# Last mixture stage: each token through its two chosen experts by sorted tiles of 256 instead of through all 14; GpSimd copies of the cross stage in eight pieces

### What does this kernel compute?

```python
def _L1_ffn_ref(h, gate_w, w1, b1, w2, b2):        # the last mixture stage
    B, S, D, E, F = (2, 256, 256, 14, 512)
    Bb, Ss, Dd = h.shape                           # here 8, 256, 256
    x = h.reshape(Bb * Ss, Dd)
    logits = x @ gate_w.T
    probs = jax.nn.softmax(logits, axis=-1)
    top2_p, top2_i = jax.lax.top_k(probs, 2)
    w = top2_p / jnp.maximum(top2_p.sum(-1, keepdims=True), 1e-10)
    hh = jnp.einsum('nd,edf->nef', x, w1) + b1
    hh = jax.nn.gelu(hh, approximate=False)
    all_out = jnp.einsum('nef,efd->ned', hh, w2) + b2
    n = jnp.arange(x.shape[0])
    out0 = all_out[n, top2_i[:, 0]]
    out1 = all_out[n, top2_i[:, 1]]
    moe_out = w[:, 0:1] * out0 + w[:, 1:2] * out1
    result = jnp.clip(x + moe_out, -100.0, 100.0).reshape(Bb, Ss, Dd)
    return result
...
    x = _layernorm(x + _L0_attn_ref(...), axis=-1)
    x = _layernorm(x + _L0_xattn_ref(ctx_1024, ctx_1024, x, ...), axis=-1)   # "cross"
    x = _layernorm(x + _L0_ffn_ref(x, ...), axis=-1)   # first mixture, 8 experts
    x = _layernorm(x + _L1_attn_ref(x, ...), axis=-1)
    x = _layernorm(x + _L1_xattn_ref(x, ctx_1024, ...), axis=-1)   # 4 decoder layers
    x = _layernorm(x + _L1_ffn_ref(x, L1_ffn_gate_w, L1_ffn_w1, L1_ffn_b1, L1_ffn_w2, L1_ffn_b2), axis=-1)
    return x
```

### What does the change do?

The last mixture stage is written anew. After routing, VectorE and two matmuls count how many tokens chose each expert, and give each (token, choice) pair a place in a list that is sorted by expert, with every expert's part rounded up to tiles of 256; there are always 30 tiles (4096/256 + 14). GpSimd scatters each token's row twice into `sorted_rows` in memory by 32 indexed DMAs. All experts' weights (28 loads of 512 KB) stay in SBUF, unsplit. Each tile then loads its 256 rows, TensorE turns them, ScalarE and VectorE split them and that expert's weights, picked with an expert number read from SBUF into a register, and the tile goes up, through Gelu, and down; its result is copied by ScalarE and stored to memory. After all tiles GpSimd fetches two result rows per token by 32 indexed DMAs, and VectorE mixes them into `acc`. Since padding rows of `sorted_rows` are read too, the first mixture stage writes 15 blocks of zeros (512 KB each) over it. In the cross stage GpSimd's copy and subtraction of 2048 columns become eight of 256 columns each. New small constants and scratch tiles are left out of the diff below.

```diff
@@ -1404,10 +1405,15 @@
                     alone(pool, *raw_in[n].at(16, i), started)
                     if before:
                         alone(pool, *split_out[n].at(0, i), started)
-                    pool.tensor_copy(high[n][:], raw[n][:]).then_inc(high_done[n].sem, 1)
+                    pieces = [slice(c, c + IMAGE // PIECES) for c in range(0, IMAGE, IMAGE // PIECES)]
+                    for part in pieces:
+                        last = pool.tensor_copy(high[n][:, part], raw[n][:, part])
+                    last.then_inc(high_done[n].sem, 1)
                     alone(pool, *high_done[n].at(1, i), started)
-                    pool.tensor_tensor(low[n][:], raw[n][:], high[n][:].bitcast(F32), ALU.subtract).then_inc(
-                        low_done[n].sem, 1)
+                    for part in pieces:
+                        last = pool.tensor_tensor(low[n][:, part], raw[n][:, part], high[n][:, part].bitcast(F32),
+                                                  ALU.subtract)
+                    last.then_inc(low_done[n].sem, 1)
                     alone(pool, *low_done[n].at(1, i), started)
                     for source, target in zip((high[n], low[n]), place(n, i)[1:]):
                         pool.dma_start(target, source[:].bitcast(F32)).then_inc(split_out[n].sem, 16)
@@ -1716,6 +1724,9 @@
                 sp.dma_start(sb3[:], w["sb3"].rearrange("(a h) -> a h", a=1)).then_inc(const_in.sem, 16)
                 sp.wait_ge(*zeroed.at(1))
                 sp.dma_start(rows[IDX:IDX + 1, :], zero_row[:]).then_inc(rows_out.sem, 16)
+                blank = clear.rearrange("(i p a) d -> i p (a d)", p=P, a=4)
+                for n in range(blank.shape[0]):
+                    sp.dma_start(blank[n], zeros[:]).then_inc(cleared.sem, 16)
                 sp.wait_ge(*sel_done.at(4 * SLOTS))
                 sp.wait_ge(*mixed.at(1))
+TT = 256
+TILES = TOK * 2 // TT + E14
+STEPS_T = TOK // TT
+def moe14_stage(nc, x_in, sorted_rows, w, out):
     xin_c = x_in.rearrange("(c t p) d -> c p t d", p=P, t=CT)
-    w1_e = w["w1"].rearrange("e (k p) f -> e p k f", p=P)
-    w2_e = w["w2"].rearrange("e (k p) d -> e p k d", p=P)
+    results = nc.dram_tensor("expert_results", (TILES * TT, D), F32, kind="Internal").ap()
+    tile_in = sorted_rows.rearrange("(i t p) d -> i p t d", p=P, t=TT // P)
+    tile_out = results.rearrange("(i t p) d -> i p t d", p=P, t=TT // P)
+    HT = TT // P
+    SL = range(2)
...
+        xTs = [hid[:].rearrange("p f c -> p (f c)").rearrange("p (k c) -> p k c", k=DT),
+               ys[:].rearrange("p s t d -> p (s t d)").rearrange("p (k c) -> p k c", k=DT)]
+        wT = hid[0:E14].rearrange("e f c -> e (f c)").rearrange("e (n c) -> e n c", n=2)
+        through_flat = wt[:].rearrange("p t e -> p (t e)")
+        through = through_flat.rearrange("p (e t) -> p e t", e=E14)
+        placing_e = placing[:].rearrange("p (e t) -> p e t", e=E14)
+        place = placing[:].rearrange("p (e t) -> p t e", e=E14)
+        larger = best_i[:].rearrange("p t k -> p (t k)")[:, 0:E14 * STEPS_T].bitcast(F32).rearrange(
+            "p (e t) -> p e t", e=E14)
+        spare = y[1].rearrange("p t d -> p (t d)")
+        best_f = spare[:, 0:NT * 8].rearrange("p (t k) -> p t k", k=8)
+        mask2 = spare[:, NT * 8:NT * (8 + E14)].rearrange("p (t e) -> p t e", e=E14)
+        ended = y[0].rearrange("p t d -> p (t d)")[:, 0:TILES * E14].rearrange("p (i e) -> p i e", e=E14)
         psT = m.ps("psT", [P, DT, CH])
+        psB = m.ps("psB", [P, CT, D])
         psL = m.ps("psL", [P, 512])
         psW = m.ps("psW", [P, 512])
-        psB = m.ps("psB", [P, CT, D])
+        psU = [[psL, psW], [m.ps("psU0", [P, 512]), m.ps("psU1", [P, 512])]]
...
+        rank = psL[:, 0:NT * E14].rearrange("p (t e) -> p t e", e=E14)
+        count = psW[:, 0:NT * E14].rearrange("p (t e) -> p e t", e=E14)
+        turn_x = [psT[:, s, :].rearrange("p (k c) -> p k c", k=DT) for s in SL]
+        down_bank = [psB[:, 2 * s:2 * s + 2, :] for s in SL]
+        back = w1_all[:].rearrange("p e n -> p (e n)")[:, 0:2 * NT * D].rearrange("p (t k d) -> p t k d", k=2, d=D)
+                for e in range(E14):
+                    sp.dma_start(w1_all[:, e].rearrange("p (k f) -> p k f", k=DT),
+                                 w["w1"][e].rearrange("(k p) f -> p k f", p=P)).then_inc(experts_in.sem, 16)
+                    sp.dma_start(w2_all[:, e].rearrange("p (k d) -> p k d", k=FT),
+                                 w["w2"][e].rearrange("(k p) d -> p k d", p=P)).then_inc(experts_in.sem, 16)
+                sp.wait_ge(*scattered.at(16 * 2 * NT))
+                for i in range(TILES + 2):
+                    if i < TILES:
+                        s = i % 2
+                        if i >= 2:
+                            sp.wait_ge(*rows_turned.at(i - 1))
+                        sp.dma_start(xr[s][:], tile_in[i]).then_inc(rows_loaded[s].sem, 16)
+                    if i >= 2:
+                        s = (i - 2) % 2
+                        sp.wait_ge(*y_kept.at(i - 1))
+                        sp.dma_start(tile_out[i - 2], y[s]).then_inc(y_out[s].sem, 16)
+            @block.gpsimd
+            def _(pool):
+                pool.wait_ge(*placed.at(1))
+                for t in range(NT):
+                    pool.wait_ge(*x_loaded[t // CT].at(16))
+                    for k in range(2):
+                        pool.indirect_dma_start(sorted_rows, bass.IndirectOffsetOnAxis(ap=pos_i[:, k, t:t + 1], axis=0),
+                                                acc[:, t, :], None).then_inc(scattered.sem, 16)
+                for s in SL:
+                    pool.wait_ge(*y_out[s].at(16 * TILES // 2))
+                for t in range(NT):
+                    for k in range(2):
+                        pool.indirect_dma_start(back[:, t, k, :], None, results, bass.IndirectOffsetOnAxis(
+                            ap=pos_i[:, k, t:t + 1], axis=0)).then_inc(fetched[t // CT].sem, 16)
...
+                pe.wait_ge(*chosen.at(1))
+                flat = mask[:].rearrange("p t e -> p (t e)")
+                pe.matmul(psL[:, 0:NT * E14], before[:], flat, start=True, stop=True)
+                pe.matmul(psW[:, 0:NT * E14], ones[:], flat, start=True, stop=True).then_inc(counted.sem, 1)
...
+                def turn_rows(i):
+                    s = i % 2
+                    pe.wait_ge(*rows_loaded[s].at(16 * (i // 2 + 1)))
+                    if i >= 2:
+                        pe.wait_ge(*nT_kept.at(i - 1))
+                    for k in range(DT):
+                        for t in range(HT):
+                            last = pe.transpose(turn_x[s][:, k, t * P:(t + 1) * P], xr[s][:, t, k * P:(k + 1) * P], ident[:])
+                    last.then_inc(rows_turned.sem, 1)
+                def up_rows(i):
+                    s = i % 2
+                    pe.wait_ge(*nT_kept.at(i + 1))
+                    pe.wait_ge(*w1_kept.at(i + 1))
+                    for bank in range(2):
+                        if i >= 2:
+                            pe.wait_ge(*gelu.at(2 * (i - 2) + bank + 1))
+                        for f in (2 * bank, 2 * bank + 1):
+                            for k in range(DT):
+                                last = split_product(pe, psU[s][bank][:, f % 2 * TT:(f % 2 + 1) * TT],
+                                                     [v[:, s, k, f * P:(f + 1) * P] for v in w1s],
+                                                     [v[:, s, k, :] for v in xT], k == 0, k == DT - 1)
+                        last.then_inc(up.sem, 1)
+                def down_rows(i):
+                    s = i % 2
+                    pe.wait_ge(*hid_split.at(i + 1))
+                    pe.wait_ge(*w2_kept.at(i + 1))
+                    if i >= 2:
+                        pe.wait_ge(*y_kept.at(i - 1))
+                    for t in range(HT):
+                        for f in range(FT):
+                            last = split_product(pe, down_bank[s][:, t, :], [v[:, s, f, t * P:(t + 1) * P] for v in hids],
+                                                 [v[:, s, f, :] for v in w2s], f == 0, f == FT - 1)
+                    last.then_inc(down.sem, 1)
+                pe.wait_ge(*bias_added.at(NC4))
+                turn_rows(0)
+                for i in range(TILES + 1):
+                    if i < TILES:
+                        up_rows(i)
+                    if i + 1 < TILES:
+                        turn_rows(i + 1)
+                    if i:
+                        down_rows(i - 1)
             @block.scalar
             def _(act):
-                for c in range(NC4):
-                    act.wait_ge(*xT_stored.at(c + 1))
-                    act.activation(xT[0][:, :, c * CH:(c + 1) * CH], xTs[c % 2][:], ACT.Copy).then_inc(xT_high.sem, 1)
...
+                def round_first(i):
+                    if i >= 2:
+                        act.wait_ge(*up.at(2 * (i - 1)))
```

(174 more changed lines are left out.)

154 lines of the change are left out of this document (16 added, 138 removed).

### What does the profiler show before the change?

One profiled execution on the slowest core, in us unless ns is written; L12 is line 12 of the kernel. 1 busy time (PEld: TensorE's weight loads), 2 busy tenths in 40 slices (PEclk: granted clock), 3 DMA queues, 4 the chain that ended last, 5 costly groups with the idle time before them and its releaser, 6 DMA issues. The chain is left out here.

```text
span 5991.3 us, 104975 instructions
## 1 busy us (share of the span) xinstructions
PE 4696.2 (78%) x36894; PEld 4345.5 (73%) x36894; DVE 3750.8 (63%) x8416; ACT 2335.1 (39%) x5332; POOL 875.3 (15%) x616
## 2 busy tenths in 40 slices
PE   3334556555688766786999999999999999579997
PEld 3333445444688535676999999999999999568896
DVE  7776998999566653324655555555555555545555
ACT  6664334433344200001555555555555555212221
POOL 2332332333444110000000000000000000000000
PEclk9998777777787856776999999999999999779998
DMA  6661000000455320003000210020002000010001
GB/s 171 168 170 38 4 4 4 4 5 2 177 183 197 99 40 8 11 7 110 15 11 11 69 37 11 11 81 25 12 11 79 27 11 9 26 47 21 21 21 35
DMA packets 179347, 297.68 MB, mean 50 GB/s; under 512 B 29489, under 2 KB 135902, under 8 KB 166944
## 3 DMA queue, kind: packets, MB, share of 16 engines
q1 hardware_dynamic: 165984, 211.93, 12.1%
q0 software_dynamic: 13248, 84.45, 4.0%
HBM read 220.26 MB, written 76.03 MB: 49 GB/s over the span
## 5 line engine op out<-in xcount | busy, mean ns | idle before, releaser
L314 ACT ACTIVATE dec_prob<-dec_logit,dec_neg_max 128x256 f32<-128x256 f32 x1024 | 512.8, 502 | 502.0 <-DVE dec_neg_max L366 501.3
L2683 POOL TENSOR_TENSOR dec_oT_low<-dec_hid,dec_oT_high 128x512 fp32r<-128x512 f32 x128 | 165.2, 1311 | 2845.3 <-DVE dec_oT_high L2757 2845.3
L263 PE MATMUL dec_psO<-dec_v,dec_pT 128*128 128x64 f32 x4096 | 513.9, 269 | 0.0
L303 ACT ACTIVATE dec_pT<-dec_psT 128x512 f32<-128x512 f32 x512 | 304.7, 595 | 505.9 <-PE dec_psT L249 503.4
L366 DVE CUSTOM_DVE_ANT_0 dec_logit<-dec_psS,dec_bias 128x256 f32<-128x256 f32 x1024 | 391.8, 420 | 173.0 <-issue 128.8
L263 PEld LDWEIGHTS dec_psO<-dec_v,dec_pT 128*128 128x128 f32 x4096 | 497.7, 192 | 0.0
L803 PE MATMUL ssm_psSum<-ssm_state,ssm_ident 128*128 128x256 f32 x1024 | 285.2, 447 | 211.7 <-POOL ssm_state L939 211.7
L803 PEld LDWEIGHTS ssm_psSum<-ssm_state,ssm_ident 128*128 128x128 f32 x1024 | 232.6, 230 | 264.1 <-POOL ssm_state L939 222.7
L502 PE MATMUL bias_psP<-bias_rhs,bias_on 128*128 128x24 bf16 x4096 | 185.0, 181 | 283.1 <-ACT bias_on L525 143.5
L939 POOL TENSOR_TENSOR ssm_state<-ssm_state,ssm_rowsC 128x4096 f32<-128x4096 f32 x32 | 293.1, 9159 | 739.7 <-DVE ssm_state L1020 739.7
L502 PEld LDWEIGHTS bias_psP<-bias_rhs,bias_on 128*128 128x128 bf16 x4096 | 174.1, 104 | 293.9 <-issue 258.6
(11 more groups left out here) (546 smaller groups left out, 14863.4 us busy)
## 6 DMA issues: line engine op xcount, KB each, us to landing
bias_spread<-bias_distT_in SPq DMA_DIRECT2D x512, 128.0 KB, 3.1
xat_raw<-dec_w_in POOLq DMA_DIRECT2D x24, 1024.0 KB, 9.6
dec_w_high<-xat_high POOLq DMA_DIRECT2D x24, 1024.0 KB, 4.3
dec_w_low<-xat_low POOLq DMA_DIRECT2D x24, 1024.0 KB, 7.3
m_w_raw<-m_w_in SPq DMA_DIRECT2D x28, 512.0 KB, 4.5
distance_bias<-bias_bo SPq DMA_DIRECT2D x64, 128.0 KB, 1.9
dec_bias_next<-distance_bias SPq DMA_DIRECT2D x32, 256.0 KB, 2.7
dec_ctxT_high<-dec_ctx_high SPq DMA_DIRECT2D x32, 256.0 KB, 2.7
```

Of the source, the lines that this page charges most:

```text
L263: last = pe.matmul(self.psO[g % 2][:, qt, columns], self.pT[:, h % 2, kt, qt * P:(qt + 1) * P], self.v[:, g % 2, kt, columns], start=(kt = ...
L303: act.activation(self.pT[:, h % 2], self.psT[:], ACT.Copy).then_inc(self.pT_kept.sem, 1)
L314: last = act.activation(self.prob[:, s % 2, qt, :], self.logit[:, s % 2, qt, :], ACT.Exp, bias=self.neg_max[:, s % 2, qt:qt + 1], scale=-1 ...
```

### How fast was the old version?

| | before |
|---|---|
| median of 3 runs | 6043.49 us (6023.34 to 6049.0) |
| profiled execution | 5992.88 us, span 5991.3 us |
| mean granted TensorE clock | 0.873 |
| TensorE busy | 4696.2 us (78%) |
| VectorE busy | 3750.8 us (63%) |
| ScalarE busy | 2335.1 us (39%) |
| GpSimd busy | 875.3 us (15%) |
| moved by DMA | 297.68 MB, mean 50 GB/s |

### What happened to the run time?

The kernel now needs 6.7% less time.

The changed kernel takes 5643.35 us (median of 4 runs, 5630.48 to 5674.62) against 6046.24 us before (4 runs, 6023.34 to 6092.87); ratio 0.9332, 95% interval 0.9264 to 0.94. The forecast was 5795 us with a range down to 5735, so the change is worth more than was foreseen. The profiled spans are 5635.4 against 5991.3 us, 355.9 us apart, while the medians lie 403 us apart; the experiments come back to that. Ratios are taken over fast runs alone, that is without runs over 1.5% above the fastest of the same kernel, so they need not be the quotient of the medians beside them.

The account below looks back on a forecast made before the run. TensorE bounded the old expert part; afterwards waits between tiles would. First tile at 5355 + 285 tiles + 52 fetching and mixing + 41 normalisation = 5733 against 5991, 258 less; perhaps 8 given back. Forecast 5795 us from 6043.5, range 5735 to 5870.

Parts of the forecast that it names:

- TensorE's pace per product: Expert loop of the last mixture stage: 633.7 us over 5376 slots, 0.118 us per slot of 256 columns.
- The tile period: Last mixture stage: 9.5 us per tile, 285 us for 30 tiles; between 8 and 12 us called the main doubt.
- this ring of waits: Last mixture stage: a tile's row load waits behind the store of the tile three before it; 9.5 us per tile.
- the turning: Each tile of the last mixture stage: TensorE turns the loaded rows before its next down product, 0.5 us.
- the landing time: Each tile's row load in the last mixture stage: 2.8 us, beside 1.1 us for store and load issue.
- the four Gelus: Each tile of the last mixture stage: four Gelus of half the 688 ns form, 1.7 us.
- the weight copy: Each tile of the last mixture stage: copy of the expert's second weights, 1.2 us.
- the 0.8 us for handovers: Each tile of the last mixture stage: handovers, added to the other waits, 0.8 us.
- The pieces in cross: Cross stage: 256-column pieces cost GpSimd 59 us, against 184 us of waiting for TensorE; effect put at nothing.
- Set-up: Before the first tile: 14.7 MB of weights take 74 us, queues shared with scatters; start at 5355 instead of 5310 us.
- the tail: After the last tile: 32 fetches 40 us, mixing and last store 12, final normalisation 41.
- blanking the sorted rows: First mixture stage: writing 7.9 MB of zeros may give back 8 us of the gain.

### Why was the prediction wrong?

**What carried the gain.** The forecast was 5795 us with a range of 5735 to 5870, and the changed kernel took 5643: it became 403 us faster by medians and 356 us by the two profiled spans. The main cause is the last mixture stage: from the decoder's last sum to the end it took 462.2 us instead of 792.3. Before, every token went through all 14 experts and TensorE was busy almost without a gap (633.7 of 640 us in the expert loop); now 30 tiles of 256 rows do the same in 230 us between the first product and the last output copy. With the tiles alone, GpSimd's copies left whole, the stage took 465.7 us and the cross stage its old 476.9, so this part needs nothing from the other. The prediction had this mechanism right, and had TensorE's pace per product right (0.118 us for 256 columns; the granted clock was 0.99 from the first tile's turning to the last output copy).

**The tile period was put too long.** The prediction said that a tile would not run at TensorE's pace, since its row load waits behind an older tile's store, and it put this ring of waits at 9.5 us: output copy, the store of that tile on SyncE's queue, the row load queued behind it, turning, row copy, four Gelus, copy of the second weights, next output copy. The ring is the right one, its size was off: 7.54 us in a steady tile, 7.39 on average. From the store's issue to the start of the turning it put 1.1 + 2.8 and it took 3.33 us, since the landing time counts from the issue (load issued at 5452.86, turning begun 2.93 us later, 2.9 us to landing) and the load's issue had been counted twice; the four Gelus were put at 1.7 and took 1.43 (the form they were taken from, four times half of 688 ns, gives 1.38), the weight copy 1.2 and took 0.94, the row copy 0.7 and took 0.50 to the next start, and the 0.8 us for handovers was not there beside them. Only the turning was longer, 0.69 against 0.5. From first product to last output copy that is 230 us instead of 285, 55 us of the miss. This wait list of the changed kernel, over 27 tiles, shows what TensorE and ScalarE wait for in it (engine and line, what it waited for, us in total, times, longest):

```profile
ACT m_xT_high L3253 <- PE m_psT L3188: 80.5, 27, 3.7
...
PE m_psT L3188 <- DMA m_xr<-sorted_rows: 31.3, 27, 1.9
```

TensorE loses 31.3 us to the rows in this stretch of 210 us. When the store was moved one tile back in the queue, so that the load no longer waited for the newest output copy, the period fell to 6.12 us and the stage to 419.9 us, and TensorE was busy for the whole of the 160 us from 5380 to 5540: the ring did set the pace, and TensorE is next behind it.

**The pieces in cross were put at nothing, and were worth 36 us.** The prediction counted what they cost GpSimd (it forecast 59 us; GpSimd was busy for 274 instead of 226 us in the stage, 48 more) and looked no further, because GpSimd had slack (184 us of waiting for TensorE). What it missed is that instructions of VectorE were held under GpSimd's, 19 of them with two inputs in SBUF and six with one in the kernel before. In the kernel before, a 128x2 operation of the norm that normally takes 0.16 us took 4.44 us and ended together with a whole-image subtraction of 4.5 us. With the pieces alone added to the kernel before, the cross stage fell from 476.9 to 435.8 us and VectorE's busy time from 292.4 to 249.7; the same operation took 0.65 us. VectorE's reductions and casts, which read PSUM, were not stretched (0.68 to 0.69 us in every kernel). The operation of 4.44 us has two inputs in SBUF, while a subtraction of 128x512 with one of its two inputs in PSUM stayed at 0.69 us in all 18 cases that began under a copy or subtraction of an image. Of the instructions with one input, in SBUF, the 128x2 operation at L137 was held for up to 3.18 us and the norm's statistics stayed at 0.41 to 0.43 us under the same subtractions; what sets the two apart was not shown. The trace of the kernel before already showed it: a stage's busy time says nothing of single operations that are 28 times their usual length.

**The gain does not grow in step with the cut.** With two pieces of 1024 columns instead of eight of 256 the stage stayed at 474.8 us: six operations of a norm were held instead of four, for up to 2.29 us each, and lost 10.8 us together instead of 10.3. With eight pieces eight operations were held, for up to 0.67 us each, and lost 3.1 us. The norm was then over 9.8 us after its first sum, before GpSimd began its next image at 11.4; in the other two kernels it ran on for 17 us and more, into the next image, and was held again.

**Set-up and end.** The first product was put 156 us after the decoder's last sum and came after 149; the tail from the last output copy was put at 93 us and took 83. The amount of the set-up was nearly right and its reason was not: the prediction had the 14.7 MB of weights set the first tile, with the scatters beside them on the same queues. But the trace has the weights on SyncE's queue and the scatters on GpSimd's, and the last weight load was issued at 5263.3 us, before the scatters began at 5268.0, and the first weight copy, which waits for all the loads, ran at 5283.7. The 32 scatters, 1.28 us from start to start, held VectorE for 39.2 us, and adding the biases took another 10 us before the first rows were turned at 5320.1. Of the 7 us of difference little can be said, since the same code took from 143 to 151 us for this stretch in four kernels. The first mixture stage became 4.9 us longer, where 8 us were forecast for blanking the sorted rows; but it took 258.7 to 261.9 us in three traces without blanking and 262.6 to 263.6 in three with it, and with the linear attention left out of both kernels the difference was 0.4 us, so blanking cost between nothing and 5 us.

**The median held more than the change.** The prediction moved a difference of spans onto the median of before. That median carries time that has nothing to do with the change: the linear attention, the same code in all kernels, took 534, 534, 541, 582, 619 and 627 us in six traces (534 in that of the kernel before, 541 in that of the changed kernel). TensorE's granted clock in it, kernel before and kernel before with the pieces alone:

```profile
2266.60:2800.80 534.20, 412.60 (x2080) 351.29 (x2080) 178.20 (x534) 40.17 (x80) 0.00 (x0) 0.69 0.05 13
```

```profile
2228.20:2855.30 627.10, 506.45 (x2080) 415.73 (x2080) 178.31 (x535) 40.46 (x80) 0.00 (x0) 0.57 0.04 11
```

Mean clock 0.69 against 0.57, with the same 2080 products and the same VectorE time (178 us): in the first no two neighbouring slices of 40 us had the same clock, which lay between 0.50 and 1.00 and was at 0.50 in four of thirteen. In the second, each of the nine full slices of 40 us from 2468 us on was at 0.50, with TensorE busy for 0.54 to 1.0 of it. With that layer left out of both kernels the medians were 5429.9 and 5063.5 us, 366.4 apart, and the runs spread over 4 and 12 us. So 361 to 366 us belong to the change (by trace 330 last stage, 36 cross, minus 5 first mixture). By subtraction, an estimate, some 37 of the 403 us are that stage's clock, which was then kinder in the changed kernel's runs; of the runs behind the two medians only one each has a trace, and those two agree in this stage (534 and 541 us). Without these 37 us the changed kernel would be near 5680 us, still below 5735, the lower end of the range. Why the clock falls into the long low stretch in some executions and not in others was not tried and stays open.

In sum, by trace: 361 us instead of 250, and of the 111 us between them 55 come from the period, 36 from cross, 17 from set-up and tail, 3 from the first mixture stage.

### What carries over to other kernels?

Add a ring of waits from issue to issue: here a landing time of 2.9 us already held the load's issue, and the instructions queued on one engine followed each other without a handover (0.50 us from the start of the row copy of 0.60 us to the first Gelu, 0.94 from the start of the weight copy of 1.09 us to the output copy). When GpSimd and VectorE are busy side by side, look at the longest instance of the short operations, not at the busy share; if it is many times its usual length, as here 4.44 us instead of 0.16, and ends with an instruction of the other engine, cut that engine's instructions well below the length of the whole chain of short ones, as here from 4.6 to 0.73 us, which took 41 us from the stage: halving them took 2. When one stage's clock changes from run to run, compare the other stages by trace, or leave that stage out of both kernels.

### What did the runs show of the hardware that was not expected?

- A 128x2 operation of VectorE in SBUF took up to 4.44 us beside a GpSimd subtraction of 2048 columns, 2.29 us beside one of 1024 and 0.68 us beside one of 256; the stage's time was 476.9, 474.8 and 435.8 us.
- In the kernel before with the pieces alone, TensorE's granted clock stayed at 0.50 for some 390 us in the linear attention (2468 to 2855 us), though it was busy for 0.88 to 1.0 of six of the nine full slices of 40 us. The whole kernel before took from 5991 to 6089 us on one chip and from 6025 to 6092 us on another, where without this layer it spread over 4 us.
- Indexed DMAs of 128 rows of 1 KB start every 1.28 us from GpSimd and land in 2.4 us (scatter) and 2.8 us (fetch); the reading of an expert number into a register left 0.02 us between the output copy and the next weight copy on ScalarE, and none between two weight subtractions on VectorE (a tile takes 7.54 us).
